# Decay rows of blocks 9 to 15 repeated over the partitions by DMA instead of by products

### What is the reference?

```python
dt = jax.nn.softplus(dt + dt_bias)                    # one value a head and step
X = hs * dt[..., None]
A_dt = A * dt                                         # (head, step)
Lmat = jnp.exp(segsum(A_dt))                          # (head, step l, step s), lower triangle
M = Gm * Lmat                                         # Gm = C B^T, one of 8 groups
Y_diag = jnp.einsum('bclsh,bcshp->bclhp', M, X)
xg = (Y_diag + D_res) * jax.nn.silu(gate)             # then RMS by group, out projection
```

### What does the change do?

For blocks 9 to 15 the decay rows are no longer spread by TensorE. GpSimd computes the f32 rows once more early on and stores them to DRAM; ScalarE issues, after the exponentials of block q (7 to 13), a DMA of 8 rows of 128 f32 values repeated over the 128 partitions (4 KB a partition, 512 KB in all) into one of two new buffers, and VectorE's scan of block q+2 reads that buffer instead of PSUM. The room comes from the output weights, which have 3 buffers instead of 4.

```diff
-WO_SLOTS = 4
+WO_SLOTS = 3
+REPEATED = 9
...
-        in_wo[0] += 2 * (in_wo[1] - in_wo[0]) // WO_SLOTS
+        in_wo[0] += (in_wo[1] - in_wo[0]) // WO_SLOTS
...
+        decay_rows = [sb(f"decay_rows{i}", [P, QH * SEQ], F32) for i in range(2)]
...
+        decay_dram = nc.dram_tensor("decay_dram", [NH, SEQ], F32).ap()
...
             GP.dma_start(seg_rows, parts[:]).then_inc(seg_stored, 16)
+            GP.tensor_scalar(sq[:, 0:SEQ], sp[:], hpar[:, 2:3], -1.0, ALU.mult, ALU.mult).then_inc(decay_kept, 1)
+            pool.wait_ge(decay_kept, 1)
+            GP.dma_start(decay_dram, sq[:, 0:SEQ]).then_inc(decay_stored, 16)
             pool.wait_ge(seg_stored, 16)
...
                     A(part, part, ACT.Exp).then_inc(exp_done, 1)
+                if REPEATED <= q + 2 < NQ:
+                    act.wait_ge(decay_stored, 16)
+                    flat = decay_dram[QH * (q + 2):QH * (q + 3), :].rearrange("(a g) t -> a (g t)", a=1)
+                    act.dma_start(decay_rows[q % 2][:], flat.to_broadcast([P, QH * SEQ])).then_inc(decay_loaded[q % 2], 16)
...
+                if q == 0:
+                    act.wait_ge(decay_stored, 16)
                 need(act, sq_steps, 2 * q - 1)
                 A(sq[:], xg[q % 2][:].rearrange("p i t -> p (i t)"), ACT.Square).then_inc(sq_done, 1)
...
-                    dve.wait_ge(seg_ready, 2 * q + half + 1)
+                    if q < REPEATED:
+                        dve.wait_ge(seg_ready, 2 * q + half + 1)
+                        decays = psS[half][:]
+                    else:
+                        dve.wait_ge(decay_loaded[q % 2], 16 * ((q - REPEATED) // 2 + 1))
+                        decays = decay_rows[q % 2][:, half * QW:(half + 1) * QW]
                     V.tensor_tensor_scan(LM[q % 2][:, half * QH // 2:(half + 1) * QH // 2, :].rearrange("p h t -> p (h t)"),
-                                         psS[half][:], keep_gt[:].rearrange("p h t -> p (h t)"), 0.0, ALU.add, ALU.mult
+                                         decays, keep_gt[:].rearrange("p h t -> p (h t)"), 0.0, ALU.add, ALU.mult
...
-                if q + 1 < NQ:
+                if q + 1 < REPEATED:
                     spread(q + 1)
```

More of the change, by code:

```diff
@@ L241, in build @@
         rows_zero = sem("rows_zero")
+        decay_kept, decay_stored, decay_loaded = sem("decay_kept"), sem("decay_stored"), [sem(f"decay_loaded{i}") for i in range(2)]
         adapter_loaded = sem("adapter_loaded")
```

### Where does the old version spend its time?

The page is one execution under the profiler, slowest core; times in us unless marked ns, Lnnn a source line. Parts: engine busy times, 40 slices in busy tenths (PEclk is TensorE's granted clock), DMA queues, the critical chain, the costliest instruction groups (busy, mean ns, idle before and its releaser), DMA issues.

```text
span 264.8 us, 5118 instructions; the slowest of 8 cores (262.5 to 264.8 us)
## 1 busy us (share of the span) xinstructions
PE 255.7 (97%) x1864; PEld 207.5 (78%) x1881; DVE 213.3 (81%) x535; ACT 148.7 (56%) x304; POOL 86.0 (32%) x136
## 2 busy tenths in 40 slices
PE   8898999999999999999999999999999999999895
PEld 6797999997878696969696969696878778646443
DVE  4335889979899689959995999699969997982694
ACT  1046467777364747576638554774557448863340
POOL 2026200013525070508442533334153511292240
PEclk9999999999999999999999999999999999999999
DMA  5999999999999989999999999999999917812001
GB/s 101 295 314 334 332 327 354 343 340 340 335 325 340 300 238 341 326 293 388 290 363 343 318 361 267 372 329 350 297 337 329 304 69 246 231 30 70 2 1 40
DMA packets 22506, 72.27 MB, mean 273 GB/s; under 512 B 11205, under 2 KB 11633, under 8 KB 15697
## 3 DMA queue, kind: packets, MB, share of 16 engines
q1 hardware_dynamic: 22185, 71.73, 86.3%
q0 software_dynamic: 144, 0.20, 0.2%
q10 hardware_dynamic: 152, 0.02, 0.0%
HBM read 69.33 MB, written 0.37 MB: 263 GB/s over the span
## 4 chain that ended last, share of the span: by engine, by line
PE 85%; DMA 5%; SPq 3%; DVE 3%; issue 1%; POOL 1%; ACT 1%; DVEq 0%; POOLq 0%; ACTq 0%
PE psH L1045 24%; PE psG L1045 23%; PE psO L1125 19%; PE psY L1097 6%; DMA wq<-in_w 5%; PE psT L1088 3%; PE psH L1125 3%; PE psS L1074 2%; POOL gs L513 1%; SPq L322 1%; PE psY L1211 1%; SPq L319 1%; PE psS L1211 1%; PE psH L1269 1%; DVE us L952 1%
## 5 line engine op out<-in xcount | busy, mean ns | idle before, releaser
L1045 PEld LDWEIGHTS psH<-hT,wq 128*128 128x128 f32 x576 | 66.8, 192 | 3.4 <-DMA wq<-in_w 1.4
L1045 PE MATMUL psH<-hT,wq 128*128 128x128 f32 x576 | 67.3, 275 | 1.2 <-DMA wq<-in_w 1.2
L1045 PE MATMUL psG<-hT,wq 128*128 128x128 f32 x576 | 67.4, 275 | 0.0
L1045 PEld LDWEIGHTS psG<-hT,wq 128*128 128x128 f32 x576 | 65.9, 192 | 0.3
L764 DVE SCALAR_TENSOR_TENSOR cv<-psH,cw,cv 128x127 f32<-128x127 f32 (+2 forms) x216 | 56.7, 337 | 2.4 <-ACT cv L526 2.4
L1125 PE MATMUL psO<-wo,xn 128*128 128x512 f32 x112 | 51.7, 604 | 0.0
L526 ACT ACTIVATE cv<-psH,cb,cw 128x128 f32<-128x128 f32 x72 | 27.1, 456 | 40.7 <-PE psH L1045 40.7
L397 POOL TENSOR_TENSOR sq<-sq 128x256 f32<-128x256 f32 x15 | 11.1, 743 | 108.7 <-ACT sq L562 108.7
L1125 PEld LDWEIGHTS psO<-wo,xn 128*128 128x128 f32 x112 | 20.1, 189 | 22.3 <-issue 22.3
L779 DVE TENSOR_TENSOR_SCAN LM<-psS,keep_gt 128x512 f32<-128x512 f32 x32 | 37.2, 1204 | 0.0
L556 ACT ACTIVATE xn<-xg,ncol 128x128 f32<-128x128 f32 x64 | 20.4, 389 | 17.0 <-DVE xg L804 17.0
(11 more groups left out here) (232 smaller groups left out, 277.4 us busy)
## 6 DMA issues: line engine op xcount, KB each, us to landing
wq<-in_w SPq DMA_DIRECT2D x36, 1024.0 KB, 18.5
wo<-out_w SPq DMA_DIRECT2D x16, 1024.0 KB, 20.0
raw<-w_gate_up SPq DMA_DIRECT2D x11, 512.0 KB, 20.2
raw<-w_down SPq DMA_DIRECT2D x4, 704.0 KB, 14.9
gu_s<-ws_dram SPq DMA_DIRECT2D x1, 1408.0 KB, 7.3
cwt<-cond_wt SPq DMA_DIRECT2D x4, 256.0 KB, 8.8
c2wt<-cond_wt SPq DMA_DIRECT2D x1, 1024.0 KB, 5.9
lat<-lora_at SPq DMA_DIRECT2D x1, 320.0 KB, 23.1
```

The source lines that it names most:

```text
L1045: last = M(ps[:, t * P:(t + 1) * P], wq[i % W_SLOTS][:, k, t * P:(t + 1) * P], hT[:, k, :], start=k == 0, stop=k == KT - 1)
```

### How fast was the old version?

| | before |
|---|---|
| time, median of 3 runs | 269.33 us (267.25 to 312.65) |
| profiled execution: time, span | 266.55 us, 264.8 us (cores 262.5 to 264.8) |
| TensorE busy | 255.7 us, 97% of the span |
| VectorE / ScalarE / GpSimd busy | 81% / 56% / 32% |
| stretch 160 to 171 us: TensorE busy, DMA share, rate | 10.95 of 11.00 us, 1.07, 325 GB/s |
| stretch 149 to 160 us: TensorE busy, DMA share, rate | 10.95 of 11.00 us, 1.02, 340 GB/s |
| stretch 204 to 215 us: TensorE busy, DMA share, rate | 10.95 of 11.00 us, 0.87, 270 GB/s |
| granted clock of TensorE | 1.0 throughout |
| bytes moved by DMA | 72.27 MB |
| TensorE's waits for another engine or a DMA, 100 to 235 us | 0.2 us |
| scan of VectorE, mean of one, 32 of them | 1204 ns |

### What was predicted before the run?

TensorE was taken to bound the stretch where the change acts; 3.1 us won minus 0.5 us lost to late transposes gave about 2.6 us faster on a base of 267 to 269 us: 266.0 us, range 263.0 to 271.0.

### Faster or slower?

The kernel now needs 6.5% more time.

The changed kernel takes 286.03 us (median; 284.63 to 297.47) against 268.29 us for the kernel before, timed beside it: a ratio of 1.0652, 95% interval 1.0599 to 1.0705, so 6.5% slower. In this and the later comparisons runs in which one half of the chip ran at a disturbed clock are left out of the ratios.

The account below looks back on a forecast made before the run.

Parts of the forecast that it names:

- TensorE gains 0.44 us a block, 3.1 us in all: On TensorE, the bounding engine: two spread products cost about 0.44 us a block; seven blocks lose them, 3.1 us saved.
- the added transfers cost 1.6 us of DMA time each, 11 us in all, at 330 GB/s: On the DMA engines: seven times 512 KB, 3.7 MB, at 330 GB/s, put 11 us in front of SyncE's transfers.
- room of 13 us for tiles: Projection tiles of turn 11: issued at 163.4 us, landing some 18.5 us later, first used at 195.4, leaving 13 us.
- about 8 us for transposes: Transposes landing at 190 us for ScalarE's unpacking at 195, with about 3 us more before TensorE notices.
- the 6 to 8 us forecast to lie in front of a transpose: Repeated rows' transfers queued ahead of block 12's transposes by then: 6 to 8 us, eating the margin before ScalarE's unpacking.
- the one-block hold of SyncE's turn costs little, as its transfers queue behind a backlog anyway: Lost output buffer holds SyncE's turn one block longer: turn 12 starts about 182 us, not 174.6; transfers land little later.
- the transposes are the tightest, and 0.5 us is lost there: Transposes issued at 175 us land at 190 for ScalarE's block 12 at 195; added rows eat that margin, 0.5 us lost.
- The named way to the other side: DMA falls behind from hold plus added transfers; TensorE waits in blocks 11 to 14, about 8 us lost, 273 us; slower 0.08.

Follow-up runs that it names:

- the same-bytes kernel: Whole change with four output-weight buffers, seven output-weight tiles loaded by half (512 KB less each), against the kernel before: 278.59 us, 1.0402 at full clock; 286.29 us, 0.9968 at clock 0.92.

### Why was the prediction wrong?

**Main cause.** The seven added transfers of repeated decay rows (512 KB each) overload DMA engines that were already full. With everything of the change but the lost buffer the kernel took 282.9 us, 1.056 of the kernel before; the lost buffer alone made 1.011; the change as a whole 1.065. The first added transfer is issued at 125 us, and from about 140 us on the weights land later: transposed weights issued between 140 and 160 us after 22.3 us instead of 16.2, those between 160 and 180 us after 24 instead of 15.5. ScalarE unpacks them in order ahead of the work TensorE waits for, stood 55.8 us for them in all, and TensorE stood in turn, 6.4 us at the first stop.

**Forecast: TensorE gains 0.44 us a block, 3.1 us in all.** Right for each block that nothing held up. The first block without products took 12.36 us where it took 12.79 before, a gain of 0.43 us, and on two cores the next one took 12.24 instead of 12.67. From block 10 on the slowest core waits, and the gain can no longer be seen in the time.

**Forecast: the added transfers cost 1.6 us of DMA time each, 11 us in all, at 330 GB/s.** This is the step that failed. On the slowest core the page puts 6.0% of 283.8 us on ScalarE's queue, that is 17.0 us for the seven, and between 130 and 180 us they ran at 189 GB/s. They also slowed the other queue. By the pages, packets of both hardware queues took 84.3% + 6.0% of 283.8 us = 256.3 us of the engines' time, against 85.4% of 268.5 us = 229.3 us with three buffers and no added transfers: 27 us, not 11. The slowest core is the worst case; in the mean of the eight cores it was 251.7 against 229.9 us, 22 us more, 15 of them in the rows' own packets. The transfers on SyncE's own queue gave 90.0% of 279.8 us = 251.8 us, 22.5 us more (20 in the mean of the cores). Counted over the packets of all eight cores between 130 and 170 us, a packet of 4 KB of feed-forward weights took 189 ns before, one of the repeated rows 304 ns after, and the 8 KB packets of the tiles went from 369 to 397 ns. Against room of 13 us for tiles and about 8 us for transposes (5 before the unpacking and 3 before TensorE notices), the 6 to 8 us forecast to lie in front of a transpose were a near miss; twice that is not. The rate of 330 GB/s was that of this kernel's mix, whose bytes are mostly in 8 KB packets, and was carried over to packets that it was not measured on.

**Forecast: the one-block hold of SyncE's turn costs little, as its transfers queue behind a backlog anyway.** Right for the lost buffer by itself. With three buffers alone a turn's transpose was issued 8 us later but landed 11.3 us after issue, where 15.5 was usual before, and the kernel took 270.2 us, 1.1% more. With the rows added the landing no longer made up for the later issue: the transpose behind TensorE's first stop was issued 9.3 us later than before (158.92 against 149.58) and took 24.25 us instead of 16.2, so it came 17.4 us later. Still, the rest of the loss beyond the added transfers alone (1.065 against 1.056) is only of the lost buffer's size.

**Forecast: the transposes are the tightest, and 0.5 us is lost there.** The place was right for the changed kernel, the size wrong. With the transposes issued ahead of the output weights' wait ScalarE's wait fell from 55.8 to 6.5 us and the time from 286.0 to 277.1 us. It stayed 3.9% above the kernel before, because raw weights and tiles then came late. With four output-weight buffers the chain that ended last went 16% through projection tiles and 7% through transposes, and TensorE waited 0.9 us for a tile: the 13 us of room forecast for the tiles were used up too.

**The named way to the other side** (both costs at once, TensorE waiting 2 us in each of blocks 11 to 14, 273 us, chance of slower 0.08) had the mechanism and neither its size nor its weight, and it took both costs where one brings most of the loss. By the starts of the blocks in the changed kernel, block 10 took 6.3 us more than 12.67, block 11 1.7, block 12 2.8 and block 13 0.8. Another 7.1 of the 19 us were lost behind the start of block 14, where the forecast had no term: the last units' transposes and a small round trip through DRAM stand in the chain there.

**Bytes or queue.** With as many output-weight bytes taken away as rows were added the kernel still took 1.040, against 1.056 with all of them; with three buffers, the products kept and the same transfers on SyncE's queue, 1.056. The Trainium skill's page "DMA: Bandwidth & Descriptors", section "Issuing engines are not separate DMA queues", says that transfers end on the same 16 engines whoever issues them. The trace agrees: between 130 and 180 us SyncE's queue had 102.7% of the engines before and 80.6% after, with ScalarE's 21.1% in the place of the rest. How long a block lasts seems to matter too: on a chip where TensorE's mean granted clock is about 0.92 (286.7 us before), the same-bytes kernel took 0.997 and the transfers on SyncE's queue 1.007. That slower blocks leave the DMA engines more time would explain it; it was seen on that one chip only.

**What stays open.** Why a row packet costs more than a feed-forward packet of the same 4 KB (304 against 189 ns). It is not the repeated addresses (with 512 KB of different addresses a packet took 307 ns and the kernel 283.8 us, in a single run), and most of the loss needs no second queue. The price also moves with what runs beside it: with the transposes issued earlier a row packet took 222 ns in the same stretch, and over the whole execution of the changed kernel 269. Rows laid out or cut in another way were not tried.

### What carries over to other kernels?

Work moved from a bound engine to DMA is only free if the DMA engines have time left, and a rate read from full engines is no sign that they have. Price an added transfer by packets of its own size and kind, and where no row shows one, let the upper end of the range hold twice the price; here the whole cost came to twice the forecast in the mean of the cores. Then compare the sum of all of them with the room of the tightest consumer, here not the big tiles but a small transposed one at the head of an in-order engine.

A long way from issue to landing is a queue, and by itself it tells neither that there is room nor that there is none. Here 1 MB took 18.5 us though it needs about 3 at 330 GB/s; with one buffer fewer the tiles issued between 140 and 200 us landed in about 13 us and the kernel took 1.1% more; with the four buffers kept and 3.7 MB added they landed in 22 to 28 us and it took 5.6% more.

### What was not expected of the hardware?

- A full set of DMA engines moved less once the rows came in: 279 GB/s instead of 337 in the same 50 us of the slowest core, 295 instead of 339 in the mean of the eight. A 4 KB packet's price was no property of its size: 189 ns for feed-forward weights, 222 to 304 ns for rows and, by the estimate above, about 300 for half tiles.
- A stop of TensorE costs more than its length. The windows of the changed kernel after the stop of 6.39 us; columns: stretch, its length, busy us of PE, PEld, DVE, ACT, POOL, granted clock, DMA share, GB/s:

```profile
186.00:190.00 4.00, 1.23 (x6) 1.24 (x7) 1.68 (x4) 3.97 (x9) 0.00 (x0) 0.53 1.12 289
190.00:194.00 4.00, 4.00 (x25) 4.00 (x25) 4.00 (x14) 0.88 (x3) 2.52 (x4) 0.61 0.93 236
194.00:198.00 4.00, 4.00 (x38) 4.00 (x37) 2.58 (x3) 0.00 (x0) 0.00 (x0) 1.00 1.06 273
```

  The clock was near its lower level of 1.2 GHz for most of 186 to 194 us, and the projection in it took 5.37 us instead of 3.74: 1.6 us on top of the stop. The Trainium skill's page "TensorE: Matmul & The Clock Gate", section "What's actually happening", has the same two levels; the trace agrees.
- The cores part: the kernel before had spans of 262.5 to 264.8 us, the changed one 269.5 to 283.8 us. On the slowest core the first added transfer was issued at 125.0 us and TensorE's first long stop began at about 182 us, four blocks later: there the room is used up slowly, and the loss then comes at once. Six of the eight cores have one block of 17.2 to 19.0 us; cores 1 and 2 have none above 14.7 us, and they are the two that end by 270 us.
